# Merged weights and neural hidden layers dealt out among 64-row products in a fused memory, MLP and attention kernel

## The chip, the cores and the metric

The kernel runs on one core of a Trainium2 chip. The metric is the device time of one execution in microseconds (us). All data and all matmuls are float32. The engines are PE (TensorE), DVE (VectorE), ACT (ScalarE), POOL (GpSimd) and SP (SyncE, which here only issues DMAs).

## The reference, cut to what matters

The input x is 4 sequences of 512 rows with 128 features. Four residual layers follow, each on a layer norm of x: a memory layer, a gated layer with weights and activations rounded to a 4-bit grid, an attention layer with its own MLP, and the gated layer again.

```
x = x + memory(ln(x));  x = x + gated(ln(x));  x = x + attention(ln(x));  x = x + gated(ln(x))

memory, per step t (state fH, sH of 64 x 64 and ns of 64):
  pred = (q_t fH + q_t sH) / 2;      u = sigmoid(sum((v_t - pred)^2)) > 0.7
  fH = a_f fH + (1 - a_f) k_t (v_t - k_t fH);   sH = a_s sH + (1 - a_s) [i_t > 0.5] k_t (v_t - k_t sH)
  ns = ns + u (nu_t - ns) 0.1;       o_t = p0 q_t fH + p1 q_t sH + p2 ns
  nu = gelu(v nm_w1^T + nm_b1) nm_w2^T + nm_b2
  out = rmsnorm(o) Wo^T

gated:     h = silu(Q(x) Q(w_gate)^T) * (Q(x) Q(w_up)^T);   out = Q(h) Q(w_down)^T     (Q: blocks of 16, 8 grid values)
attention: q = elu(h wq proj) + 1, k = elu(h wk proj) + 1, causal linear attention over 16 heads of 64, then an MLP with gelu
```

## The kernel before, in words

**Work and stages.** The recurrence of the memory is done in chunks of 128 steps. Two sequences form a pair (`i` = 0, 1); a pair has TT = 8 chunks (`n`), and each has two memories (`m`, fast and slow). For a pair the stages are: norms, keys, queries and values (`memory_inputs`, `gates`); transposes of the keys; the key products k k^T and k q^T (lines 1801 and 1802), whose operands are 64 rows high, and which DVE multiplies with decay masks (`lat`, lines 470 and 473); six levels that invert a triangular matrix by squaring (`level`, k = 0 to 5: PE lines 1506 and 1491, DVE lines 487 and 479, ACT line 1151, POOL line 974); the inverse's block mask and its transposes (`inverse`, PE line 1842); right sides (line 1851); the lower-block products (line 1860, copied out by ACT in `lower_sides`, then line 1869, subtracted by DVE in `lower_rows`), with operands 64 rows high; transposes of the right sides (line 1878, copied by ACT at line 1328); and the carry over the four chunks `c` (lines 1892 to 1916), at whose end DVE decides on surprise.

**Work laid between.** Every engine runs one instruction list written out by hand; engines meet at counting semaphores. Into the lists of the memory pairs are woven: the neural layers (`neural_hidden`, PE line 1474 and Gelu on ACT line 1143; `neural_values`, PE line 1480 and DVE line 461), in the levels that `NEURAL` names; the rounding of the gated layer's weights (pair 0); the memory output of pair 0 (levels 0 and 1 of pair 1); the merging of the attention projections, `merged` (line 1761): for each of eight blocks `p`, wq or wk times the projection, 128 x 128 x 128, result in banks 6 and 7, copied over the weights by ACT; and gated layer 0 (`f` = 0) in pair 1. For that layer DVE scales and rounds the input (`ffn_scaled_down`, `ffn_exponents`, `ffn_rounded`), PE transposes it (`ffn_yT`) and multiplies each of four chunks with the gate and up weights (`gate_up_of`, line 1558) into banks 6 and 7, ACT takes Silu and copies (`gate_up_out`), POOL multiplies (`product`), DVE takes block maxima (`scales`), POOL divides (`scaled`), DVE rounds (`to_grid`), POOL scales up again (`rescaled`), and PE transposes (`turn_hidden`) and multiplies (`down`) between the carry chunks of pair 1. Gated layer 1 starts in the chunks of pair 1 too: `ffn_yT(1)` and four `gate_up_of(1, c)`; behind them on PE stands `attention_yT(0)` and the attention loop over 32 head pairs `p`, which fills the rest of the time.

**Buffers.** Key products use banks 4 and 5 in turn, levels banks 0 to 3 (by n mod 4) and their transposes 4 and 5. Hidden layers, values, merged weights, gate-and-up products and memory output all use banks 6 and 7. The Gelu output of pair 0 lies in `kd` and that of pair 1 in `su`. POOL's `decayed(i)` makes the decayed keys `kd` (line 987) and queries `qTs` (line 990), which ACT waits for ahead of the copies of line 1328, and PE ahead of the carry.

**Order around the change, before.** Pair 0: hidden layers in level 0 and values in level 1; `merged("wqT")` as one block ahead of the lower-block products, `merged("wkT")` as one block behind them. Pair 1: hidden layers in level 2 (they wait for the memory output in the same banks), values in level 3; DVE's `ffn_scaled_down(0)` behind level 2, `ffn_exponents(0)` and `ffn_rounded(0)` behind level 3; the transposes and two gate-and-up products in level 4, two in level 5. POOL does `decayed`, then both `product`, both `scaled`, both `rescaled`. DVE does both `scales` behind `first_rows` and both `to_grid` behind `coefficients`. Chunk 2 has `ffn_yT(1)` and `gate_up_of(1, 0)`, chunk 3 two more, the last stands behind the loop.

## Time and profile before

| | |
|---|---|
| time, median of 3 runs (lowest, highest) | 731.03 us (726.64, 732.18) |
| the profiled execution | 730.36 us, span 728.6 us |
| instructions in the span | 12116 |
| busy share of the span: PE, DVE, ACT, POOL | 85%, 72%, 41%, 32% |
| mean granted clock of TensorE | 0.909 |
| HBM read and written | 5.47 MB, 1.57 MB |

### The profile page before, as it was taken

The numbers are of one execution on the slowest core, as the hardware profiler recorded it, in microseconds if no ns is written. First come the engines' busy times: TensorE is split into PE (matmuls) and PEld (weight loads), VectorE is DVE, ScalarE is ACT, GpSimd is POOL, SyncE is SP. The second block draws the span as 40 slices with busy tenths as digits, with TensorE's granted clock in tenths as the row PEclk, the third lists the DMA queues.
The fourth block names the chain that finished last, engine by engine and source line by source line (L and its number), as shares of the span: only waits on it lengthen the run. The fifth ranks groups of instructions, "written<-read, shape, count | busy, mean of one in ns | idle before, by whom it ended". The sixth has DMA issues, their size and how long they took to land.

```text
span 728.6 us, 12116 instructions
## 1 busy us (share of the span) xinstructions
PE 622.4 (85%) x4239; PEld 511.6 (70%) x4239; DVE 521.5 (72%) x1371; ACT 296.5 (41%) x615; POOL 233.4 (32%) x288
## 2 busy tenths in 40 slices
PE   3999699687877777899999999999999989998554
PEld 2679688466676665688877868797887766986434
DVE  6757954866775786788849948977599388664965
ACT  1424333412433213434464348444743555454341
POOL 1357610554445213442133104211331042112332
PEclk9869977857999678999999999999999999999796
DMA  5400000000000000000000000000000000000000
GB/s 152 177 1 2 1 2 0 1 0 1 1 1 1 1 1 0 1 1 2 2 1 1 2 1 1 1 1 1 1 2 9 7 2 1 1 16 1 1 15 14
DMA packets 7409, 7.81 MB, mean 11 GB/s; under 512 B 1206, under 2 KB 6838, under 8 KB 7222
## 3 DMA queue, kind: packets, MB, share of 16 engines
q1 hardware_dynamic: 7350, 7.04, 3.1%
q8 instruction: 35, 0.57, 0.3%
q14 instruction: 24, 0.20, 0.1%
HBM read 5.47 MB, written 1.57 MB: 10 GB/s over the span
## 4 chain that ended last, share of the span: by engine, by line
PE 58%; DVE 28%; issue 7%; ACT 4%; POOL 2%; DMA 0%; POOLq 0%; DVEq 0%; SPq 0%; ACTq 0%
PE PS L1558 5%; PE PS L1506 5%; PE PS L1669 4%; PE PS L1641 3%; PE PS L1585 3%; PE PS L1611 2%; PE PS L1612 2%; PE PS L1667 2%; PE PS L1618 2%; PE PS L1650 2%; PE PS L1680 2%; DVE LBD L479 2%; PE PS L1491 2%; PE PS L1869 2%; DVE bst L402 2%
## 5 line engine op out<-in xcount | busy, mean ns | idle before, releaser
L1032 POOL TENSOR_TENSOR LBD<-LBD 128x130 f32<-128x130 f32 x32 | 16.7, 521 | 193.7 <-DVE LBD L680 193.7
L1669 PE MATMUL PS<-kT,R 128*128 128x65 f32 x512 | 72.2, 263 | 2.5 <-POOL LBD L1034 2.1
L1669 PEld LDWEIGHTS PS<-kT,R 128*128 128x128 f32 x512 | 67.8, 191 | 8.3 <-issue 7.1
L673 DVE TENSOR_TENSOR R<-PS,w_a 128x512 f32<-128x512 f32 x64 | 41.1, 684 | 41.1 <-PE PS L1641 41.1
L652 DVE SCALAR_TENSOR_TENSOR LAT<-PS,LXc 128x512 f32<-128x512 f32 x64 | 41.1, 684 | 33.7 <-ACT LXc L1219 33.6
L1151 ACT COPY LTb<-PS 128x256 f32<-128x256 f32 x80 | 28.3, 375 | 82.4 <-PE PS L1491 82.2
L1212 ACT ACTIVATE LXc<-PS 128x512 f32<-128x512 f32 x64 | 38.2, 597 | 51.5 <-PE PS L1611 42.3
L1506 PE MATMUL PS<-LXc,LTb 128*128 128x128 f32 (+1 forms) x384 | 55.3, 288 | 0.0
L1506 PEld LDWEIGHTS PS<-LXc,LTb 128*128 128x128 f32 x384 | 52.1, 206 | 4.7 <-issue 3.4
L974 POOL TENSOR_TENSOR LXc<-LBD 128x128 f32<-128x128 f32 x80 | 37.3, 471 | 38.5 <-DVE LBD L479 36.5
L1558 PE MATMUL PS<-w_gu,YTf 128*128 128x352 f32 x128 | 44.5, 473 | 3.1 <-ACT su L1186 1.7
L959 POOL TENSOR_TENSOR nrstd<-nvar,mhalf 128x4 f32<-128x4 f32 (+1 forms) x26 | 25.3, 972 | 61.1 <-DVE nvar L409 60.4
L1491 PE MATMUL PS<-w_a,LBD 128*128 128x128 f32 x160 | 30.9, 291 | 15.0 <-DVE LBD L479 12.5
L1667 PE MATMUL PS<-LBD,LAT 128*128 128x130 f32 x192 | 42.3, 302 | 0.0
L1618 PE MATMUL PS<-w_b,YTa 128*128 128x128 f32 x256 | 35.0, 280 | 5.4 <-DVE LAT L652 5.4
L479 DVE TENSOR_TENSOR LBD<-PS,w_s 128x256 f32<-128x256 f32 x80 | 33.3, 418 | 8.6 <-PE PS L1506 8.5
L487 DVE TENSOR_TENSOR LXc<-LXc,PS 128x128 f32<-128x128 f32 x80 | 22.6, 283 | 23.2 <-PE PS L1506 22.5
L1618 PEld LDWEIGHTS PS<-w_b,YTa 128*128 128x128 f32 x256 | 31.7, 192 | 10.4 <-DVE LAT L652 7.8
L1015 POOL TENSOR_TENSOR su<-sg,su 128x704 f32<-128x704 f32 x16 | 26.7, 1689 | 34.2 <-ACT sg L1190 22.6
L1641 PE MATMUL PS<-LAT 64*128 64x128 f32 x512 | 37.2, 285 | 0.0
L1219 ACT ACTIVATE LXc<-LXc 128x512 f32<-128x512 f32 x64 | 36.5, 621 | 0.1
L1027 POOL TENSOR_TENSOR su<-fb,hs_sc 128x704 f32<-128x704 f32 x16 | 23.2, 1452 | 36.8 <-DVE fb L638 36.8
(273 smaller groups left out, 1553.6 us busy)
## 6 DMA issues: line engine op xcount, KB each, us to landing
w_b<-pack_b SPq DMA_DIRECT2D x1, 3011.0 KB, 12.3
X<-x SPq DMA_DIRECT2D x4, 256.0 KB, 3.6
y<-X SPq DMA_DIRECT2D x3, 256.0 KB, 2.3
w_a<-pack_a SPq DMA_DIRECT2D x1, 322.5 KB, 4.7
zscr<-pows SPq DMA_DIRECT2D x1, 256.0 KB, 2.0
zscr<-YTf SPq DMA_DIRECT2D x1, 256.0 KB, 2.6
decay_t<-zscr SPq DMA_DIRECT2D x4, 64.0 KB, 2.1
y<-X SPq DMA_DIRECT2D x2, 128.0 KB, 1.8
```

Source lines behind the costliest of these rows:

```text
L479: return v.tensor_tensor(LBD[:, n].rearrange("p m (h k) -> p m h k", h=2), spread(compact, 2, 2), spread(w["diag"].rearrange("p (h k) -> p ...
L652: v.scalar_tensor_tensor(to[:, p % 2], bk, 0.0, ex, ALU.max, ALU.add).then_inc(e[n + "_ready"], 1)
L673: v.tensor_tensor(SC[:, p % 2, :, h, :], sc, spread(tri, 1, NT), ALU.mult).then_inc(e["sc_ready"], 1)
L974: g.tensor_tensor(LXc[:, n, :, 0:HB], LBD[:, n, :, 0:HB], LBD[:, n, :, HB:P], ALU.add).then_inc(e["lc_ready"], 1)
L1212: a.activation(low, bk, ACT.Relu, scale=-1.0).then_inc(e[n + "min_ready"], 1)
L1491: ins = t.transpose(bank(4 + n % 2)[:, m * P:(m + 1) * P], LBD[:, n, m, :], ident)
L1506: ins = t.matmul(bank(n % NB)[:, m * P + lo:m * P + hi], LTb[:, n, m, :], LXc[:, n, m, lo:hi], start=True, stop=True)
L1558: ins = t.matmul(gu_bank(f, c, j)[:, 0:NF], YTf[:, c * P:(c + 1) * P], w_gu[:, j * NF:(j + 1) * NF], start=True, stop=True)
L1618: ins = t.matmul(bank(0)[:, c * P:(c + 1) * P], YTa[:, s % 2, c * P:(c + 1) * P], w["wv"][:, head_cols(p)], start=True, stop=True)
L1641: ins = t.matmul(bank(3 + h)[:, c * P:(c + 1) * P], KTp[rows, p % 2, c * P:(c + 1) * P], QT[rows, p % 2, c * P:(c + 1) * P], start=True, s ...
L1667: t.matmul(to, QT[:, p % 2, c * P:(c + 1) * P], KVs[:, p % 2, c - 1], start=True, stop=False, skip_group_check=True)
L1669: ins = t.matmul(to[:, h * DV:(h + 1) * DV], SC[:, p % 2, c, h, :], VV[:, p % 2, c, h, :], start=(c == 0), stop=True, skip_group_check=True)
```

## The change

Eight edits, all of order, place or banks; the work done is the same.

1. The hidden layers of both pairs go from the levels to the key products: pair loop positions n = 2 and 5, into banks 0 and 1 in place of 6 and 7. In pair 1 the wait for the memory output moves from them to the values. On ACT their Gelus stand ahead of all levels. Level 0 gets a wait for the Gelu outputs (n = 0 and 1). The values stay in level 1 of pair 0 and go from level 3 to level 2 in pair 1.
2. `merged("wqT")` is dealt out over the key products of pair 0, one block `p` behind each pair's products, and `merged("wkT")` over the first lower-block products. ACT's copy of the q weights goes ahead of the levels.
3. In SP's queue pack b goes ahead of pack f and two input tiles.
4. DVE of pair 1: `ffn_scaled_down(0)` in the middle of level 2, `ffn_exponents(0)` behind level 2, `ffn_rounded(0)` in the middle of level 3.
5. Transposes of gated layer 0 at the end of level 3, all four gate-and-up products in level 4 (PE and ACT).
6. POOL: both `product(0, k)` and `scaled(0, 0)` ahead of `decayed(1)`, `scaled(0, 1)` behind it.
7. DVE: `scales(0, 0)` behind the inverse masks, `to_grid(0, 0)` ahead of `lower_rows`.
8. Gated layer 1: `ffn_yT(1)` in chunk 3, `gate_up_of(1, 0)` behind chunk 3, the other three behind the loop.

```diff
-        NEURAL = ((0, 1), (2, 3))
+        NEURAL = (1, 2)
@@ SP
+            sp.dma_start(packed["b"][:], pack["b"]).then_inc(s_pack["b"], 16)
             sp.dma_start(packed["f"][:], pack["f"]).then_inc(s_pack["f"], 16)
             for s in range(NQ, B):
                 sp.dma_start(of(X, s), x_of(x_in, s)).then_inc(s_x[s], 16)
-            sp.dma_start(packed["b"][:], pack["b"]).then_inc(s_pack["b"], 16)
@@ DVE
+                        if i == 1 and (k, n) == (2, 3):
+                            ffn_scaled_down(0)
+                        if i == 1 and (k, n) == (3, 3):
+                            ffn_rounded(0)
...
                         if k == 2:
-                            ffn_scaled_down(0)
-                        if k == 3:
                             ffn_exponents(0)
-                            ffn_rounded(0)
                 for n in range(TT):
                     inverse(i, n)
+                if i == 1:
+                    scales(0, 0)
...
                 else:
-                    scales(0, 0)
                     scales(0, 1)
+                    to_grid(0, 0)
                 for n in range(TT):
                     lower_rows(i, n)
                 coefficients(i)
                 if i == 1:
-                    to_grid(0, 0)
                     to_grid(0, 1)
@@ POOL
                 compact(i, 4)
+                if i == 1:
+                    for k in range(NG):
+                        product(0, k)
+                    scaled(0, 0)
                 decayed(i)
...
-                    for k in range(NG):
-                        product(0, k)
-                    for k in range(NG):
-                        scaled(0, k)
+                    scaled(0, 1)
@@ ACT
+                for q in range(NQ):
+                    neural_hidden(i, q)
+                if i == 0:
+                    a.wait_ge(s_mg_psum, 1)
+                    a.copy(wq_p, PS[:, 6:8, :].rearrange("p a n -> p (a n)")).then_inc(s_mg, 1)
                 for k in range(LEVELS - 1):
+                    if i == 1 and k == 4:
+                        gate_up_out(0, 0)
...
+                        if i == 1 and (k, n) == (3, 4):
+                            ffn_yT(0)
+                        if i == 1 and k == 4 and n in (0, 2, 4):
+                            gate_up_out(0, 1 + n // 2)
@@ PE
             def neural_hidden(i, q):
+                t.wait_ge(e["kT_ready"], i * TT + NB + q + 1)
+                t.matmul(bank(q), w_nm[:], YTa[:, q], start=True, stop=True).then_inc(e["nm_psum"], 1)
+
+            def neural_values(i, q):
+                t.wait_ge(e["gn_ready"], i * NQ + q + 1)
                 if i:
                     t.wait_ge(e["x1_ready"], NQ)
+                else:
+                    t.wait_ge(s_mg, 1)
...
                 if k == 0:
                     t.wait_ge(e["lt0_ready"], i * TT + n + 1)
+                    if n < NQ:
+                        t.wait_ge(e["gn_ready"], i * NQ + n + 1)
...
+            def merged(name, p):
+                ins = t.matmul(bank(6 + p // 4)[:, (p % 4) * P:(p % 4 + 1) * P], w[name][:, p * P:(p + 1) * P], w["projbd"],
+                               start=True, stop=True)
+                if p == NP - 1:
+                    ins.then_inc(s_mg_psum, 1)
@@ PE, behind the key products of chunk n
+                    if i == 0:
+                        if n == 0:
+                            t.wait_ge(s_pack["b"], 16)
+                            t.wait_ge(s_nm, 2)
+                        merged("wqT", n)
+                    if n in (2, 5):
+                        neural_hidden(i, n // 5)
@@ PE, levels
-                            if (k, n) == (4, 3):
+                            if (k, n) == (3, 7):
                                 ffn_yT(0)
-                            if (k, n) in ((4, 5), (4, 7)):
-                                gate_up_of(0, (n - 5) // 2)
-                            if (k, n) in ((5, 1), (5, 5)):
-                                gate_up_of(0, 2 + n // 5)
+                            if k == 4 and n % 2:
+                                gate_up_of(0, n // 2)
@@ PE, lower-block products
                 if i == 0:
-                    merged(0, "wqT")
+                    t.wait_ge(s_wt, 2)
                 for n in range(TT):
...
                     ins.then_inc(e["z_psum"], 1)
+                    if i == 0:
+                        merged("wkT", n)
...
-                if i == 0:
-                    merged(1, "wkT")
@@ PE, chunks of pair 1 (ACT alike)
-                        if c == 2:
+                        if c == 3:
                             ffn_yT(1)
-                        if c == 3:
-                            gate_up_of(1, 1)
...
-                        if c == 2:
+                        if c == 3:
                             gate_up_of(1, 0)
-                        if c == 3:
-                            gate_up_of(1, 2)
-            gate_up_of(1, 3)
+            for c in range(1, NT):
+                gate_up_of(1, c)
             attention_yT(0)
```

## Rows read from the trace of the kernel before

**Rows 1.** Page: the engines' busy time, and the issues of DMAs (KB, us to landing)
```profile
PE 622.4 (85%) x4239; PEld 511.6 (70%) x4239; DVE 521.5 (72%) x1371; ACT 296.5 (41%) x615; POOL 233.4 (32%) x288
...
w_b<-pack_b SPq DMA_DIRECT2D x1, 3011.0 KB, 12.3
```

**Rows 2.** Windows, pair 0: length, busy us (instructions) of PE, PEld, DVE, ACT, POOL; clock
```profile
32.90:42.10 9.20, 9.20 (x22) 5.96 (x20) 6.17 (x16) 0.00 (x0) 6.35 (x12) 0.50 0.01 2
42.10:49.90 7.80, 7.80 (x33) 6.73 (x33) 3.30 (x8) 1.12 (x3) 4.17 (x9) 0.50 0.00 0
49.90:53.90 4.00, 3.22 (x22) 2.33 (x21) 2.63 (x5) 2.46 (x7) 2.23 (x4) 1.00 0.00 0
...
61.70:67.60 5.90, 5.64 (x50) 5.24 (x49) 4.56 (x17) 2.81 (x9) 4.66 (x10) 1.00 0.02 6
...
99.40:104.50 5.10, 4.07 (x37) 3.34 (x36) 0.82 (x4) 3.31 (x8) 0.00 (x0) 1.00 0.00 0
104.50:110.80 6.30, 6.30 (x34) 5.97 (x30) 2.97 (x7) 0.55 (x2) 0.00 (x0) 0.50 0.01 3
110.80:114.40 3.60, 3.60 (x18) 3.60 (x18) 2.80 (x9) 0.00 (x0) 0.00 (x0) 0.50 0.00 0
```

**Rows 3.** Windows, pair 1, with the same columns
```profile
152.30:163.10 10.80, 9.80 (x23) 6.27 (x21) 8.09 (x23) 0.00 (x0) 6.54 (x13) 0.50 0.00 0
...
187.00:197.20 10.20, 7.86 (x54) 6.06 (x53) 8.89 (x34) 5.34 (x12) 6.40 (x11) 1.00 0.01 2
195.60:198.90 3.30, 2.58 (x21) 2.17 (x21) 3.18 (x8) 1.87 (x5) 1.49 (x2) 1.00 0.02 5
197.20:205.60 8.40, 7.66 (x67) 7.19 (x66) 6.95 (x24) 2.63 (x8) 3.82 (x10) 1.00 0.00 0
205.50:210.00 4.50, 2.01 (x18) 1.81 (x16) 4.33 (x7) 0.63 (x2) 0.96 (x1) 1.00 0.00 0
205.60:220.00 14.40, 10.23 (x63) 8.72 (x62) 8.94 (x22) 6.24 (x15) 6.55 (x11) 0.88 0.01 1
220.00:226.30 6.30, 6.01 (x42) 5.03 (x40) 2.27 (x9) 1.98 (x5) 6.12 (x4) 1.00 0.00 1
226.30:232.30 6.00, 3.41 (x17) 2.00 (x18) 4.42 (x9) 2.53 (x7) 2.12 (x2) 0.88 0.01 1
...
251.00:259.30 8.30, 3.94 (x18) 3.33 (x17) 8.02 (x18) 1.01 (x4) 2.99 (x2) 0.50 0.00 0
```

**Rows 4.** Timeline of PE, key products and one hidden layer: start us, us
```profile
30.05 0.59 PE L1802 MATMUL PS<-kT 64*128 64x256 f32 x2
30.48 0.59 PE L1801 MATMUL PS<-kT 64*128 64x256 f32 x2
...
46.03 1.91 PE L1474 MATMUL PS<-YTa,w_nm 128*128 128x512 f32 x2
```

**Rows 5.** Timeline of DVE, maskings of two pairs
```profile
30.78 0.69 DVE L470 TENSOR_TENSOR LAT<-PS,decay_t 128x512 f32<-128x512 f32 x1 [2.05 <-PE PS L1802]
...
32.00 0.69 DVE L470 TENSOR_TENSOR LAT<-PS,decay_t 128x512 f32<-128x512 f32 x1
```

**Rows 6.** Timeline of SP's queue, the issue of pack b
```profile
16.45 0.51 SPq L330 DMA_DIRECT2D w_b<-pack_b  x1
```

**Rows 7.** Timeline of ACT, the table load ahead of Silu
```profile
214.79 1.28 ACT L1183 ACT_TABLE_LOAD   x1
```

**Rows 8.** Timeline of POOL, decayed keys and queries of pair 1
```profile
217.81 2.16 POOL L987 TENSOR_TENSOR kd<-kqk,kdcol 128x512 f32<-128x512 f32 x2
220.05 4.77 POOL L990 TENSOR_TENSOR qTs<-kT,pows 64x1024 f32<-64x1024 f32 x2
```

**Rows 9.** Timeline of PE, gate-and-up products of layer 1
```profile
280.71 1.42 PE L1558 MATMUL PS<-w_gu,YTf 128*128 128x352 f32 x4 [0.54 <-ACT su L1186]
...
285.64 1.42 PE L1558 MATMUL PS<-w_gu,YTf 128*128 128x352 f32 x4 [0.99 <-ACT su L1186]
```

48 lines of the change are left out of this document (7 added, 41 removed).

## The prediction

> **What bounds the kernel now.** I read the page first: PE is busy 85% of the span [rows 1], more than any other engine. Busy says nothing of speed, so next come the windows, cut at the limits of the stages, with the granted clock beside the busy time. From 32.9 to 42.1 PE is busy 9.20 of 9.20 us with key products and its granted clock is 0.50, which is 1.2 GHz; it stays there to 49.9 and is 1.00 (2.4 GHz) in 49.9 to 53.9 [rows 2]. The products have operands 64 rows high. The lower-block products of pair 0 show the same: 1.00 in 99.4 to 104.5, then 0.50 in 104.5 to 114.4 [rows 2]. A full-height level keeps 1.00 over 5.9 us [rows 2]. In pair 1 the products run at 0.50 again, and from 251.0 to 259.3 DVE is the busy engine (8.02 of 8.30) and PE waits [rows 3]. So the bound is PE at half clock in pair 0, and PE and DVE in turn in pair 1; the attention loop behind (from 288) isn't touched.
>
> **Prices.** The products of one chunk (called a pair below: two matmuls of 256 columns, four instructions) take 0.86 us at full clock, twice the step from 30.05 to 30.48 [rows 4], and double that, 1.71, at half: 22 instructions in 9.20 us are 0.42 each [rows 2]. DVE's masking of one pair takes 1.22 (30.78 to 32.00) [rows 5]. One neural hidden layer of one sequence is one matmul of 512 columns, shown as two instructions: 1.91 at half [rows 4], so 0.95 at full. One merged block of eight is the 3.60 us of 110.8 to 114.4 at half [rows 2]: 0.45 per product at half, 0.23 at full.
>
> **Part 1, key products of pair 0: 7.0 us gained.** Per pair PE now issues 0.86 + 0.23 = 1.09 us at full clock, less than DVE's 1.22. Pairs 2 and 5 also carry a hidden layer of 0.95, of which some 0.6 each is exposed. Following both engines from 32.1, the last masking ends at 41.9, and PE is free for level 0 at 40.6. A level at full clock takes 5.9 [rows 2]; level 0 has narrower products, the new waits on the Gelu outputs are long met (ACT has nothing else there), and the hidden layers and their Gelus are gone from it. It ends at about 46.5, where before it ended at 53.9: 7.4. The DVE rescaling of the gate weights behind it starts earlier by the same; I take 7.0. The merged weights need pack b; it is moved ahead of pack f and two tiles of X in SP's queue. It took 12.3 us to land [rows 1] from 16.45 [rows 6] and now goes out three issues, about 1.5 us, earlier, so it lands near 27.3, before the first use at 30.4; even a landing at 28.8, as before, would do. Pack f and X are used behind 73 and 91 us, so the move past them costs nothing. Between 7.4 gained and 7.1 lost (clock at half throughout, worked out with the rivals).
>
> **Part 2, lower-block products of pair 0: 7.8 us gained.** The stretch from 97.5 to 114.4 is 16.9 us: two merged blocks (1.9 and 3.6), first products to 104.5, second ones to 110.8 at half clock [rows 2]. The first block has gone to the key products; the second is dealt out one product per pair. First products at full clock take 0.43 a pair, so eight times 0.66 is 5.3; ACT's copies keep up, as the copy of the merged q weights no longer stands among them (seven copies and that one were 3.31 busy). The second products at full clock take half of 6.3, some 3.2, and 0.5 is lost between. Sum 9.1, gain 7.8. Between 0 (all at half: 8 x 1.3 + 6.3 = 16.7) and 8.
>
> **Does the clock hold?** In both stretches it fell while PE ran 64-row operands alone; it was 0.50 with PE wholly busy, so lack of work isn't what it answers to here. It came back behind the full-height hidden layer (46.03) [rows 4]. The change puts full-height matmuls between all the 64-row ones. I judge it 6 to 1 that the clock stays up. The Trainium skill (TensorE: Matmul & The Clock Gate, Why this matters for your kernels) says instead to keep the engine free of idle gaps between bursts, and busyness then gives 2.4 GHz. By that rule a stretch busy 9.20 of 9.20 should have been at full clock already, and filler can't help it: the result is the last rival. The trace disagrees with that rule as the only cause: it has 0.50 in that stretch [rows 2].
>
> **Part 3, key products of pair 1: 1.0 us gained, between -2 and 3.3.** Only the two hidden layers come in, nothing merged. The stretch to 163.1 is 10.8 us at 0.50 [rows 3]. If it stays so, two layers of 1.91 less 1.9 us of PE waits that cover them cost 2. If they lift the clock for a few microseconds, products go at DVE's pace and 3.3 is gained. I take the middle, nearer to gain.
>
> **Part 4, levels 2 to 5 of pair 1: 3.2 us gained.** Before, they take 10.2, 8.4, 14.4 and 6.3 us [rows 3], 39.3 in all. Level 2: the hidden layers (1.9), their table load and stalls of ACT go, the values (1.7) come in, and DVE's scaling block of 3.3 [rows 3] stands behind the fourth pair; PE can run four pairs ahead, so some 1.0 is exposed: 10.7. Level 3: the values go; the exponent part (2.5 of the block of 4.5 [rows 3]) stands ahead of it, the rounding (2.1) in the middle, the transposes (0.5) behind: 9.4. Level 4: the block of 4.5 is gone from its head, all four gate-and-up products are in it; they share two banks with ACT's copies, and the Silu table load of 1.28 [rows 7] is exposed once: 5.9 + 4 x 1.2 + 1.5 = 12.2. Level 5 is bare: 3.8. Sum 36.1. Bounds: -2 (inserted DVE blocks wholly exposed) and 6.
>
> **Part 5, from inverse to first carry of pair 1: 5.8 us gained.** DVE's eight inverse masks took 4.42 us while POOL multiplied; POOL now finishes both multiplications in level 4 and 5, and I give the masks 8 x 0.33 (17 DVE instructions of a bare level took 4.56 [rows 2], 0.27 each): 1.8 saved there, and with the transposes less at half clock 1.9 to the right sides. The decayed queries (4.77 us) and keys (2.16) [rows 8] now stand behind scaled(0, 0) on POOL, which waits for DVE. With masks done at 226 and the scales at 227.5, scaled(0, 0) and then 6.9 us of decaying end near 236; the first to need them is ACT before its copies of the right sides, near 243, so 7 us of slack hide it. If the cover were gone the whole 6.9 would show. DVE has 8.02 us of work between coefficients and first carry [rows 3], two roundings and one set of statistics (1.5): one rounding (3.3, and 0.6 of stall beside POOL's rescaling) moves ahead of the lower rows, where four banks of PSUM cover most of it. Gain 3.9. Together 5.8, bounds 1 and 9. PE, busy only 3.94 of those 8.30, no longer waits for the hidden layer; DVE is what is late next.
>
> **Part 6, start of attention: 5.8 us lost.** The first gate-and-up products of layer 1 were dealt out in chunks 2 and 3; now one is behind chunk 3 and three behind the loop. The carry chain there is DVE's, so nothing is gained. A product and its two copies take (285.64 - 280.71) / 2 = 2.47 us [rows 9]. Before, two of the four were done by the end of chunk 3; now two more cycles follow it, less 0.9 that chunk 3 ends sooner: 2 x 2.47 - 0.9 = 4.0, plus 1.8 as the chunks in front are thin on PE and the first products find half clock. Between 2.5 and 7. attention_yT stands behind them on PE, the attention copy on ACT, and the whole loop behind that.
>
> **Sum.** 7.0 + 7.8 + 1.0 + 3.2 + 5.8 - 5.8 = 19.0. The profiled execution took 730.4 us (span 728.6 and 1.8 around it), 0.7 under the median of the runs shown, well inside what a measurement can tell from no change (about 1%). 730.4 - 19.0 = 711.4; forecast 711.
>
> **Rivals.** *More than that, 704:* part 3 gives 3.3 (2.3 more), the lower-block products of pair 1 keep full clock too (3.2 more) and the gate-and-up chain loses 4.0 (1.8 more). For it: no idle wait as before 255.7. Against: nothing full-height is put among the second products of pair 1. 12 in 100.
> *Pair 1 gives nothing, 718:* the DVE blocks set between pairs stall PE by what they save behind, so parts 3 to 6 net -2 instead of 4.2: 730.4 - 14.8 + 2 = 717.6. For it: level 2 already had PE busy only 7.86 of 10.2 [rows 3]. 18 in 100.
> *Slower, 736:* the clock stays at half among the key products. There each pair costs 1.71 + 0.45 and PE is the bound by 0.9 over DVE's 1.22, so six pairs and two layers take 16.8 instead of 10.3 (6.5 more); level 0 no longer holds the hidden layers (3.4 less) but also loses what lifted the clock at 49.9, and its second half runs at 1.2 GHz (4 more): 7.1 lost. Part 2 gives 0, part 3 loses 2, part 6 loses 5.8, parts 4 and 5 still give 9.0: 730.4 + 5.9 = 736.3. It decides once the granted clock between 33 and 40 reads 0.50. By the rule of the Trainium skill quoted above the time would be this one. 15 in 100.
>
> **Chances.** Forecast 55, more 12, pair 1 nothing 18, slower 15 in 100. Range 702 to 729: from the better case with its bounds to where a half-hearted clock (one of two stretches) ends. Faster by over 1% (below 723.7) 0.82, within 1% 0.12, slower by over 1% 0.06, as even the slow case mostly stays within it.
>
> **What would show it.** In the profile after: granted clock 1.00 from 33 to 50 and through both lower-block loops of pair 0; maskings at a step of 1.22; level 1 begins near 47; PE starts the right-side transposes of pair 0 some 15 us earlier; masks of the inverse in pair 1 without a long one; first carry of pair 1 about 25 us earlier; attention_yT then only 19 earlier, with four gate-and-up products of layer 1 in a row ahead of it. A clock of 0.50 in the key products, or right-side copies of ACT waiting for POOL's decayed queries, would make it wrong.

## The result, and the profile after

The kernel after takes 723.4 us against 731.0 us, medians of eight executions each (722.2 to 725.1 and 726.6 to 736.3); the ratio is 0.9935, 95% interval 0.9908 to 0.9963. In a second comparison it was 0.9891 (0.9856 to 0.9925). The ratios leave disturbed executions out. So it is about 0.9% faster, in the direction that was forecast, and 12 us short of the 711 us. The profiled execution took 723.5 us with a span of 721.7, against 728.6 before: 6.9 us less.

The page, engines' busy time and the landing of pack b:

```profile
PE 617.3 (86%) x4239; PEld 502.9 (70%) x4239; DVE 521.8 (72%) x1371; ACT 297.3 (41%) x615; POOL 233.9 (32%) x288
...
w_b<-pack_b SPq DMA_DIRECT2D x1, 3011.0 KB, 10.4
```

PE does the same 4239 instructions in 5.1 us less busy time [rows 1]. Where it did them, the windows after show (columns as in [rows 2]):

```profile
29.30:42.90 13.60, 13.60 (x54) 8.19 (x53) 8.44 (x22) 2.24 (x5) 7.26 (x13) 1.00 0.00 1
42.90:48.70 5.80, 5.59 (x51) 5.09 (x50) 5.05 (x12) 3.42 (x8) 5.46 (x12) 1.00 0.00 0
93.60:101.50 7.90, 7.90 (x49) 5.61 (x48) 2.54 (x10) 2.83 (x8) 0.00 (x0) 1.00 0.00 0
101.50:105.20 3.70, 3.70 (x35) 3.48 (x33) 2.89 (x7) 0.11 (x1) 0.00 (x0) 1.00 0.00 0
138.70:141.90 3.20, 2.69 (x13) 2.06 (x12) 2.02 (x5) 1.78 (x4) 0.79 (x2) 1.00 0.00 0
141.90:155.50 13.60, 13.60 (x26) 7.17 (x24) 7.89 (x22) 1.37 (x2) 6.33 (x12) 0.50 0.00 0
...
277.60:281.90 4.30, 1.96 (x4) 0.68 (x4) 0.00 (x0) 2.82 (x4) 1.34 (x2) 1.00 0.00 0
281.90:292.10 10.20, 9.14 (x41) 7.55 (x42) 4.16 (x9) 2.23 (x7) 0.99 (x2) 0.50 0.01 2
```

In pair 0 the clock is full through the key products and level 0 (29.3 to 48.7), where it was half for the most part, and through both lower-block loops (93.6 to 105.2), where it was half from 104.5 on. But PE is busy 13.60 of 13.60 in the key products, which the forecast had at DVE's pace. In pair 1 the products come in at full clock and run at 0.50 from 141.9 on; and the first heads of the attention, from 281.9, run at 0.50, where before they had 1.00.

PE's timeline in pair 0's key products shows why it is the bound there: a product of keys starts 0.53 us after the one ahead (30.95, 31.48, 32.01), not 0.43 as in [rows 4], and the merged product takes 0.41 (32.01 to 32.42), not 0.23:

```profile
30.95 0.70 PE L1798 MATMUL PS<-kT 64*128 64x256 f32 x2
31.48 0.59 PE L1799 MATMUL PS<-kT 64*128 64x256 f32 x2
32.01 0.49 PE L1757 MATMUL PS<-w_b 128*128 128x128 f32 x2
32.42 0.70 PE L1798 MATMUL PS<-kT 64*128 64x256 f32 x2
```

A chunk takes 1.47 us at full clock, where the sum of prices was 1.09. In the lower-block loop of pair 0 the merged products come 1.00 us apart, where the sum was 0.66:

```profile
94.16 0.49 PE L1757 MATMUL PS<-w_b 128*128 128x128 f32 x2
94.58 0.65 PE L1858 MATMUL PS<-R,LAT 64*64 64x128 f32 x4
95.16 0.49 PE L1757 MATMUL PS<-w_b 128*128 128x128 f32 x2
```

The gain at each limit between stages is the start of the same PE product (or, on DVE, of the last power of the levels and of W(0), the first subtraction of the carry), before less after. The steps made of it:

| step | forecast | in the profile |
|---|---|---|
| part 1, to the first transposes of level 1 of pair 0 | +7.0 | +4.5 |
| part 2, to the transposes of pair 0's right sides (into gT) | +7.8 | +4.7 |
| carry and gates of pair 0, to the first key product of pair 1 | 0 | +1.4 |
| part 3, key products of pair 1, to its level 0 | +1.0 | -3.3 |
| part 4, levels of pair 1 | +3.2 | +1.9 |
| part 5, from the last power to first carry (W(0)) | +5.8 | +4.9 |
| part 6, to the attention transposes | -5.8 | -3.2 |
| attention transposes to first outputs | 0 | -3.6 |
| the rest | 0 | -0.3 |
| sum | +19.0 | +6.9 (rounded steps add to 7.0) |

One more wait is new in pair 1. On DVE's timeline, the two first grid steps of the gate-up, moved ahead of the lower rows, take 2.38 and 1.59 us (0.52 and 0.53 before, last section), and the lower rows stand behind them; on PE's, the second lower-block products wait 3.47 us for DVE:

```profile
227.72 2.38 DVE L357 TENSOR_SCALAR fm<-sg 128x704 int32<-128x704 int32 x1
230.14 1.59 DVE L358 TENSOR_SCALAR fm<-fm 128x704 f32<-128x704 f32 x1
...
233.62 1.45 DVE L506 TENSOR_TENSOR R<-R,PS 64x256 f32<-64x256 f32 x4
```

```profile
234.19 1.08 PE L1869 MATMUL PS<-LBD,LTb 64*64 64x128 f32 x4 [3.47 <-DVE R L506]
```

The 1.4 us gained between the pairs were not forecast. The second group of key transposes of pair 1 stands there; it took 1.50 us at a granted clock of 1.00, and 2.80 at 0.52 in before. What gave it the clock was not tried by itself.

### The profile page after: what moved, and what is told of

Read it like the earlier page. It is cut to its first block, busy times and chain, and to the rows that moved or that the text cites. A ratio compares the mean times of both kernels' runs of the same rounds, so it can differ in the third digit from the quotient of the medians.

```text
span 721.7 us, 12124 instructions
## 1 busy us (share of the span) xinstructions
PE 617.3 (86%) x4239; PEld 502.9 (70%) x4239; DVE 521.8 (72%) x1371; ACT 297.3 (41%) x615; POOL 233.9 (32%) x288
## 4 chain that ended last, share of the span: by engine, by line
PE 56%; DVE 30%; issue 7%; ACT 4%; POOL 2%; DMA 0%; POOLq 0%; DVEq 0%; SPq 0%; ACTq 0%
PE PS L1559 5%; PE PS L1507 4%; PE PS L1670 4%; PE PS L1642 3%; PE PS L1612 3%; PE PS L1586 3%; PE PS L1613 2%; PE PS L1619 2%; PE PS L1651 2%; PE PS L1668 2%; DVE LBD L479 2%; PE PS L1681 2%; DVE bst L402 2%; PE PS L1798 2%; PE PS L1490 2%
## 5 line engine op out<-in xcount | busy, mean ns | idle before, releaser
L1507 PE MATMUL PS<-LXc,LTb 128*128 128x128 f32 (+1 forms) x384 | 53.1, 280 | 0.0
L1507 PEld LDWEIGHTS PS<-LXc,LTb 128*128 128x128 f32 x384 | 49.3, 198 | 1.8 <-POOL LXc L971 0.5
L1642 PEld LDWEIGHTS PS<-LAT 64*128 64x128 f32 x512 | 31.9, 191 | 5.5 <-issue 5.5
```

The lines of the kernel that those rows point to most:

```text
L1507: ins = t.matmul(bank(n % NB)[:, m * P + lo:m * P + hi], LTb[:, n, m, :], LXc[:, n, m, lo:hi], start=True, stop=True)
L1642: ins = t.matmul(bank(3 + h)[:, c * P:(c + 1) * P], KTp[rows, p % 2, c * P:(c + 1) * P], QT[rows, p % 2, c * P:(c + 1) * P], start=True, s ...
```

## The experiments

All start from the kernel after. Medians stand for the whole; since single kernels moved by some us with the history of the granted clock (more of that below), the verdict on a stage is read from the stage in the profile. Ratios are against the kernel before.

### Changes of operand height (part 1 and 2)

**two_by_two.** Both loops deal the merged products out two at a time:

```diff
-                        merged("wqT", n)
+                        if n % 2:
+                            merged("wqT", n - 1)
+                            merged("wqT", n)
...
-                    if i == 0:
+                    if i == 0 and n % 2:
+                        merged("wkT", n - 1)
                         merged("wkT", n)
```

> The merged blocks go two at a time behind every odd chunk instead of one behind each, in both of pair 0's loops. Theory: the 0.4 us by which a chunk of key products takes longer than its parts (1.47 us against 1.09) is a price for each change between 64-row and 128-row operands; with half the changes half of it goes: 8 x 0.2 us in the key products and 1 to 1.4 us in the z products, together 2.5 to 3.2 us, 720.2 to 721 us, if the clock still holds. Rival: the price belongs to each 64-row or merged product as such, so nothing changes: 723 to 724 us.

721.0 us (720.5 to 724.3), ratio 0.9895 (0.9864 to 0.9927). PE's timeline:

```profile
30.53 0.59 PE L1798 MATMUL PS<-kT 64*128 64x256 f32 x2
30.96 0.59 PE L1799 MATMUL PS<-kT 64*128 64x256 f32 x2
31.48 0.71 PE L1757 MATMUL PS<-w_b 128*128 128x128 f32 x4
32.16 0.67 PE L1798 MATMUL PS<-kT 64*128 64x256 f32 x2
```

Level 0 starts 12.3 us after the first key product (13.4 in after). The step is 0.43 between two key products (30.53, 30.96) and 0.52 from the last one to the merged ones (31.48). Two chunks without hidden layer take some 2.6 us instead of 2.95, and the lower-block part, from its first product at 93.17 to the start of gT at 103.43, takes 10.3 us instead of 11.6. So the price hangs on changes; the first theory's 2.5 to 3.2 us came as 2.4.

**half_height.** The merged products contract over 64 of 128 rows, so the merged weights lack half of their sum:

```diff
-w[name][:, p * P:(p + 1) * P], w["projbd"],
+w[name][0:HB, p * P:(p + 1) * P], w["projbd"][0:HB],
```

> The merged products contract over the first 64 rows alone; so the merged weights lack half of their sum, and all else is as after. Theory: what holds the clock in pair 0's key products is the height of the merged products' operands; with 64 rows everywhere the granted clock falls to 0.50 within 29.3 to 42.9 us although the same instructions run, and level 0 starts 2 to 6 us later; the price for a change of height, 0.4 us a chunk, is seen to go wherever the clock is full. Rival: the number of products and the time without a gap decide; the clock stays at 1.00 and level 0 starts at the same 42.9 us, or up to 3 us sooner if the changes of height cost and are gone.

One execution, 728.1 us. The timeline of PE, that of DVE, and the windows of the key products and of the lower-block part:

```profile
34.28 0.38 PE L1757 MATMUL PS<-w_b 64*128 64x128 f32 x2
34.50 0.59 PE L1798 MATMUL PS<-kT 64*128 64x256 f32 x2
34.93 0.59 PE L1799 MATMUL PS<-kT 64*128 64x256 f32 x2
35.37 0.38 PE L1757 MATMUL PS<-w_b 64*128 64x128 f32 x2
```

```profile
34.48 0.69 DVE L470 TENSOR_TENSOR LAT<-PS,decay_t 128x512 f32<-128x512 f32 x1 [1.08 <-PE PS L1799]
...
35.70 0.69 DVE L470 TENSOR_TENSOR LAT<-PS,decay_t 128x512 f32<-128x512 f32 x1
```

```profile
28.40:40.50 12.10, 11.89 (x54) 8.61 (x53) 9.06 (x22) 2.45 (x6) 6.82 (x12) 1.00 0.01 1
91.40:109.40 18.00, 18.00 (x82) 14.28 (x81) 5.48 (x17) 2.94 (x8) 0.00 (x0) 0.61 0.00 0
```

With one height, the chunk from 34.28 to 35.37 takes 1.09 us, the forecast's sum to the hundredth, and the steps are 0.43 and 0.22. The 0.38 us by which after's 1.47 exceeds it is the price of two changes of height. The stretch gains less than eight times that: level 0 starts 12.1 us after the first key product, 13.4 in after, for now DVE sets the pace with maskings 1.22 us apart. My other expectation was not tested in the key products: the clock stayed at 1.00, but the two hidden layers among them are still 128 rows high, and the expectation overlooks them. In the lower-block part, where the merged products had been the only tall ones, it did fall, to a mean of 0.61.

### Who holds the clock in pair 0

**merged_back.** Both merged weights go back to their blocks of eight, and ACT's copy of the q weights with them; the hidden layers stay between the key products:

```diff
-                        merged("wqT", n)
...
                 if i == 0:
+                    t.wait_ge(s_pack["b"], 16)
                     t.wait_ge(s_wt, 2)
+                    for p in range(NP):
+                        merged("wqT", p)
...
-                    if i == 0:
-                        merged("wkT", n)
...
+                if i == 0:
+                    t.wait_ge(s_mg, 1)
+                    for p in range(NP):
+                        merged("wkT", p)
```

> The merged weights alone go back to where they were (two blocks of eight, before and behind the lower-block products of pair 0); the neural layers and all else stay as after. Theory: the merged blocks are what keeps TensorE's clock full beside 64-row products, so pair 0's key products and its level 0 fall back to 0.50; with the two hidden layers at half clock added, level 0 starts 3 to 4 us later than after's 42.9 us, level 1 8 to 9 us later than 48.7 us, and the lower-block part costs its 4.2 to 4.7 us again: 733 to 737 us, slower than the kernel before itself. Rival: the merged blocks only fill gaps and the clock of level 0 does not depend on them; then only the lower-block part goes back, 727 to 729 us.

725.9 us (721.1 to 733.6), ratio 0.9911 (0.9882 to 0.994). Neither theory. The windows:

```profile
29.30:40.30 11.00, 9.88 (x36) 5.93 (x36) 7.80 (x20) 1.97 (x5) 6.82 (x12) 1.00 0.01 1
...
93.90:104.10 10.20, 9.17 (x82) 8.29 (x82) 5.46 (x13) 3.85 (x9) 0.00 (x0) 1.00 0.01 2
127.60:139.00 11.40, 7.09 (x34) 5.79 (x33) 7.83 (x9) 4.33 (x10) 8.24 (x4) 0.50 0.00 0
139.00:161.10 22.10, 22.10 (x41) 12.36 (x42) 11.08 (x29) 2.91 (x5) 9.09 (x16) 0.50 0.00 0
```

The clock was full through the key products with the hidden layers alone among them, and level 0 started at 40.3 us, 2.6 us sooner than after. It was full in the lower-block part with nothing among its products, in the same order as in before, where it fell to 0.50 at 104.5 us [rows 2]. Pair 0 came to its first carry product 1.3 us sooner than after; the median is worse for what came later: from 127.6 to 161.1 us the clock was half, 33.5 us on end.

**neural_back.** The other half: in pair 0 the hidden layers (on ACT their Gelus) go back into level 0, the merged products stay.

```diff
-                    if n in (2, 5):
+                    if i == 1 and n in (2, 5):
                         neural_hidden(i, n // 5)
...
+                        if i == 0 and k == 0 and n in (3, 6):
+                            neural_hidden(i, n // 6)
```

> In pair 0 alone the neural hidden layers go back into level 0; the merged blocks stay between the key products. With merged_back (hidden layers alone there: clock 1.00, level 0 at 40.3 us) this is the other half of a pair. Theory 1: any 128-row products among the 64-row ones will do, so the merged blocks alone hold 1.00 as well; level 0 starts about 2.1 us sooner than after's 42.9 us and its two hidden layers then cost it as much: 722.5 to 724.5 us, as after. Theory 2: the hidden layers (512 columns each) are what holds the clock; without them it falls to 0.50 within the key products, level 0 starts 3 us or more later than in after, 727 to 731 us.

723.4 us (722.9 to 724.8), ratio 0.9906 (0.9872 to 0.9939); level 0 starts 11.8 us after the first key product (13.4 in after), and 29.5 to 41.3 us is at a granted clock of 0.99. As theory 1 had it: with either kind of tall product alone pair 0 had its clock. That the products are the cause does not follow yet. In pair 1 of after the hidden layers alone stand among the key products, as in pair 0 of merged_back, and the clock there was 0.50.

**z_back.** Only the second merged weight returns to its block:

```diff
-                    if i == 0:
-                        merged("wkT", n)
...
+                if i == 0:
+                    for p in range(NP):
+                        merged("wkT", p)
```

> Only the second merged weight goes back behind the lower-block products of pair 0, in one block; the first stays among the key products. Theory: with merged_back the clock stayed at 1.00 there without any merged block between the products, so the interleaving gives no clock; the price for changes of height goes (lower-block loop 5.3 us rather than 8.0), the block costs 1.7 to 2 us behind it, gT starts 0.5 to 1.5 us sooner after the right sides than the 16.0 us of after: 721.5 to 723.5 us. Rival: the interleaving keeps the clock; without it lower-block products and block run at 0.50 as in the kernel before, gT starts 19 us or more after the right sides, 726 to 729 us.

729.8 us (721.2 to 731.3, ten executions), ratio 0.9962 (0.993 to 0.9995), beside 0.9891 for after in the same comparison: some 5 us slower. The one profiled took 721.2 us and had the clock in this part:

```profile
88.20:93.60 5.40, 5.40 (x34) 5.28 (x33) 3.48 (x13) 0.37 (x1) 1.41 (x2) 0.67 0.00 0
93.60:103.20 9.60, 9.27 (x82) 8.36 (x82) 7.26 (x20) 2.94 (x8) 0.00 (x0) 1.00 0.01 2
```

From the right sides (88.20) to gT (103.16) it needs 15.0 us where after needs 16.0, though its right sides ran in part at half clock. From the first lower-block product on, at full clock in both, it is 9.6 against 11.6. So dealing the products out costs 2.0 us where the clock holds anyway; but the median sides with the rival. The mean granted clock was 0.929 in the profiled execution and 0.916 in six of the other nine, which took 729.8 to 731.3 us. That they lost it in this part is argued, since none of them was profiled.

**All profiles side by side.** Mean granted clock from the first product of a stretch to the next stage, in the 18 profiled executions of this document:

| stretch | products of 128 rows among it | profiles | clock |
|---|---|---|---|
| key products, pair 0 | none | before | 0.63 |
| | merged, hidden or both | the 17 others | 0.99 to 1.00 |
| key products, pair 1 | none | before, pair1_back | 0.60 |
| | hidden | 11 | 0.50 to 0.59 |
| | hidden and fillers (next part) | 5 | 1.00 (three), 0.92, 0.50 |
| lower-block part, pair 0 | none | before | 0.67 |
| | none | merged_back, z_back, four_m | 1.00 each |
| | none (merged of 64 rows) | half_height | 0.61 |
| | merged | 13 | 1.00 |

In the lower-block part a block of eight merged products stands behind the stretch's short ones where none are among them. Merged products of full height, dealt out, went with a full clock each time. Without them, one and the same order of products is found at either clock.

### Pair 1's key products (part 3)

**pair1_filler, filler_early.** One product without use behind each chunk, or behind the first three (`n < 3`):

```diff
                         merged("wqT", n)
+                    else:
+                        t.matmul(bank(7)[:, 0:P], ident, w["tri"],
+                                 start=True, stop=True)
```

> One matmul of 128 rows and 128 columns without use (its result goes to bank 7, which nobody reads) is added behind each chunk of pair 1's key products, as pair 0 has its merged blocks there. Theory: the clock falls to half in these products (0.50 from 141.9 to 155.5 us, TensorE never idle) for what the 64-row products do to it and not for idleness; with the filler it stays at 1.00, as in pair 0, a chunk takes 1.47 us rather than 1.7, and the hidden layers about 1.0 rather than 2.07 us each: 3 to 5 us faster, 718.5 to 720.5 us, although TensorE does more. Rival: the engine's busyness decides, it is busy already, so the clock stays at half and the eight extra matmuls cost at least 8 x 0.11 to 8 x 0.43 us: 724 to 727 us.

> The filler matmul of the run with one behind each chunk of pair 1's key products is kept only behind chunks 0 to 2; chunks 3 to 7 have none. In half_height the clock came in full into pair 0's products and stayed full although every operand had 64 rows, and in after it came in full into pair 1's and fell after 3.2 us. Theory: 64-row products hold a full clock but do not win it back, and what lets it fall is the gap ahead of them; then three fillers at the start are enough, 1.00 up to level 0, which starts 14 to 15.5 us after the first key product (15.4 us with eight fillers, 20.4 us with none). Rival: the products need the filler all along; the clock falls a few chunks after the last filler, and level 0 starts 17 to 19 us after the first key product.

With eight: 720.4 us (719.4 to 728.8), ratio 0.9897 (0.9839 to 0.9955). With three: one execution, 720.1 us. Windows of the one with eight, then of the one with three:

```profile
138.30:153.70 15.40, 15.21 (x58) 9.00 (x58) 11.09 (x29) 3.24 (x7) 8.61 (x15) 1.00 0.00 0
```

```profile
138.70:150.60 11.90, 10.51 (x39) 6.17 (x38) 8.72 (x23) 3.19 (x7) 5.68 (x10) 1.00 0.00 0
150.60:155.00 4.40, 4.28 (x10) 2.00 (x10) 2.36 (x7) 0.00 (x0) 3.42 (x7) 0.68 0.00 0
```

Eight more products, and level 0 starts 15.4 us after the first key product instead of 20.4: 5.0 us for work that computes nothing. Three give 16.3 us, between the theory's 14 to 15.5 and the rival's 17 to 19: the chunks behind the last filler, one hidden layer among them, ran at full clock too, with PE waiting for DVE between them, and the clock went only behind 150.6, with the sums of the neural layer. The rival (busyness decides) fails in what it said of the filler, and after has PE busy 13.60 of 13.60 at 0.50. But the filler did two things at once: it put 128 rows between the short products, and it filled the wait that PE has before the clock falls (busy 2.69 of 3.20 us from 138.7 to 141.9 in after). No run has fillers of 64 rows, so which of the two held the clock is not shown. Downstream, the eight-filler kernel was 6.2 us ahead of after at gT of pair 1 (231.55 against 237.76) and only 2.3 at the attention transposes (273.74 against 276.06): stages behind it met another clock than in after (0.67 from 265.0 to 273.7 us, in the gate-up products of layer 1; after had 1.00 from 270.0 to 281.9).

**pair1_back.** Pair 1's neural layers, first feed-forward input and its gate-up return to levels 2 to 5 on PE, ACT and DVE:

```diff
-        NEURAL = (1, 2)
+        NEURAL = (1, 3)
...
-                    if n in (2, 5):
+                    if i == 0 and n in (2, 5):
                         neural_hidden(i, n // 5)
...
+                        if i == 1 and k == 2 and n in (3, 6):
+                            neural_hidden(i, n // 6)
...
-                            if (k, n) == (3, 7):
+                            if (k, n) == (4, 3):
                                 ffn_yT(0)
```

> In pair 1 alone the two neural layers, the first feed-forward input and its gate-up go back to levels 2 to 5 as before; pair 0 and all else stay as after. Theory: the hidden layers cost 2 x 2.07 us among key products at half clock, more than the 2 x 0.5 to 1 us that they cost in level 2 at full clock, so level 0 of pair 1 starts about 4 us sooner after its first key product than in after (16.3 us instead of 20.4), the levels take 1 to 3 us longer, and the whole gains 1 to 3 us: 720.5 to 722.5 us. Rival: levels 2 to 5 lose the 3.2 us that the move was forecast to give and DVE sets their pace again, so it comes out at the same 723 to 725 us or slower.

724.0 us (722.5 to 731.0), ratio 0.9924 (0.9901 to 0.9947). The products and sums took 17.1 us to level 0, the levels 59.7 instead of 57.8. The theory had the second right and the first too rosy (16.3). The inverse behind them was slower again, and from first key product to first carry product it is 102.9 us in both kernels. Moving pair 1's layers is worth about nothing while the clock is half there.

### Grid order and the start of the attention (parts 5 and 6)

**grid_back.** The grid order of pair 1 goes back on POOL and DVE:

```diff
-                if i == 1:
-                    for k in range(NG):
-                        product(0, k)
-                    scaled(0, 0)
                 decayed(i)
...
-                    scaled(0, 1)
+                    for k in range(NG):
+                        product(0, k)
+                    for k in range(NG):
+                        scaled(0, k)
...
-                if i == 1:
-                    scales(0, 0)
...
+                    scales(0, 0)
                     scales(0, 1)
-                    to_grid(0, 0)
...
+                    to_grid(0, 0)
                     to_grid(0, 1)
```

> The orders of the gate-up grid in pair 1 go back: GpSimd's products and first scaling behind its decays, VectorE's scales and first grid step behind first_rows and coefficients; all else as after. Theory: this order gave the 4.9 us of the step from inverse to first carry (forecast 5.8), so the first carry product of pair 1 comes 4 to 6 us later than 241.6 us, and the end by as much: 727 to 729.5 us. Rival: the 3.5 us for which TensorE waits at 234.2 us for VectorE, whose grid steps are stretched beside GpSimd's, eat the gain, and the old order is only 0 to 2 us slower: 723.5 to 725.5 us.

734.4 us (730.3 to 738.0, ten executions), ratio 1.0051 (1.0022 to 1.008); after, in the same comparison, had 0.9891. Undone, this part takes back the whole gain of the change and more. The first carry product of pair 1 (L1888) starts 8.2 us later than in after (L1890):

```profile
249.10 0.87 PE L1575 MATMUL PS<-w_a,su 128*128 128x128 f32 x3 [4.36 <-issue]
249.77 1.06 PE L1888 MATMUL PS<-St,kT 128*128 128x128 f32 x4
```

```profile
240.97 0.85 PE L1577 MATMUL PS<-w_a,su 128*128 128x128 f32 x3
241.62 1.15 PE L1890 MATMUL PS<-St,kT 128*128 128x128 f32 x4
```

That is more than the order was worth against before: from the last power of the levels to W(0), DVE needs 33.3 us in before, 28.4 in after and 35.8 here. POOL's decayed queries and products (213.7 to 222.1 us) lie beside most of DVE's eight inverse masks here, and these take 6.9 us (4.5 in before, 2.8 in after). The forecast of 5.8 is to be held against the 4.9.

**gateup_back.** The first gate-up products of layer 1 return to chunks 2 and 3 of the carry (PE; ACT alike):

```diff
-                        if c == 3:
+                        if c == 2:
                             ffn_yT(1)
+                        if c == 3:
+                            gate_up_of(1, 1)
...
-            for c in range(1, NT):
-                gate_up_of(1, c)
+                            gate_up_of(1, 2)
+            gate_up_of(1, 3)
```

> The last step of the change is undone: the second feed-forward input goes back to chunk 2 of pair 1's carry and the first gate-up products to its chunk 3. Theory: in the kernel after, three gate-up cycles moved behind the last carry chunk (3.2 us between W(0) of pair 1 and the attention transposes) and the half clock that follows them (0.50 from 281.9 to 292.1 us, 3.6 us lost up to the first output transposes) both come of this move, so undoing it gives 5 to 7 us: 716 to 718 us against 723.4, with a granted clock of 1.00 at the start of the attention. Rival A: only the three cycles come back, the clock there stays half: 720 to 721 us. Rival B: the fitting of gate-up work between the chunks delays the carry by as much as it saves: 722 to 724 us.

720.7 us (719.6 to 721.7), ratio 0.9876 (0.9855 to 0.9898). Its attention transposes start at 272.54 us, 3.5 sooner than after's, and its first outputs 3.5 sooner as well: rival A. The half clock behind (0.53 from 279.4 to 289.4 us) is not this move's doing.

**attn_filler.** Twelve products without use where PE waits 3.35 us ahead of the first value projection:

```diff
             project(0)
+            t.wait_ge(e["pf_ready"], NPAIR * TT)
+            for _ in range(12):
+                t.matmul(bank(5)[:, 0:P], ident, w["tri"],
+                         start=True, stop=True)
             project_values(0)
```

> Twelve matmuls of 128 rows and 128 columns without use (into bank 5) stand between the first two projections of the attention and its first value projection, where TensorE waits in after and the clock then is 0.50 from 281.9 to 292.1 us. Theory: that gap is what takes the clock away; with it filled the clock is 1.00 there, the value projections, scores and states take half their time, and the first output products start 2.5 to 3.6 us sooner: 719.5 to 721 us. Rival: the clock is already lost by the thin work of the carry and the waits ahead of the attention, 0.50 stays, and the fillers cost up to 12 x 0.1 us: 723 to 725 us.

720.5 us (719.7 to 721.4), ratio 0.9865 (0.9844 to 0.9887). The window up to the first outputs:

```profile
278.40:288.80 10.40, 9.23 (x68) 6.96 (x67) 4.55 (x10) 6.01 (x11) 1.68 (x4) 1.00 0.01 2
```

Full clock, and the outputs start at 288.85 instead of 292.85; 3.6 of these 4.0 us come behind the attention transposes. Theory right in that filling the wait was enough to have the clock. That the wait is what takes it away is not shown: before has the same wait at the same place, and the clock stayed:

```profile
293.80 1.16 PE L1618 MATMUL PS<-w_b,YTa 128*128 128x128 f32 x8 [3.35 <-DVE LAT L652]
```

```profile
293.80:299.50 5.70, 5.70 (x42) 4.12 (x42) 3.36 (x8) 1.92 (x5) 1.07 (x3) 1.00 0.01 3
```

### Clock from execution to execution

**shift.** Eight products without use ahead of pair 0's key products:

```diff
+                if i == 0:
+                    t.wait_ge(e["kT_ready"], 1)
+                    for _ in range(8):
+                        t.matmul(bank(4)[:, 0:P], ident, w["tri"],
+                                 start=True, stop=True)
                 for n in range(TT):
```

> Eight matmuls of 128 rows and 128 columns without use stand ahead of the first key product of pair 0 (8 x 0.21 = 1.7 us, or 0.9 us as far as they cover a wait); nothing else is touched, so all later work comes that much later in unchanged order. Theory 1: the clock is decided anew from stretch to stretch by what TensorE happens to be doing then, so stages switch clock when they merely come later; some stage differs from after by 2 us or more in length at another granted clock, and the whole differs from 723.4 + 0.9 to 1.7 us by 2 us or more, either way. Theory 2: each stage has the clock that its own work earns; all stages keep their lengths, 724.3 to 725.1 us.

724.9 us (722.1 to 730.2, ten executions), ratio 0.998 (0.9926 to 1.0034), beside a median of 730.1 for before. Six executions came at 724.3 to 725.3 us, as theory 2 had it, one at 722.1, three at 727.5 to 730.2, as theory 1 allows. The profiled one took 730.2: level 0 of pair 0 starts 1.74 us late, level 0 of pair 1 5.8 us late, with the clock half from 131.7 to 164.8 us.

**after_again.** The same kernel as after, no edit.

> The kernel after, unchanged, against the kernel before once more, in more rounds and on whichever chip comes. Theory 1: the clock is decided by moments that differ from execution to execution, so single executions fall in groups some us apart, as those of before did beside the last four runs (718.97 to 737.33 us at mean granted clocks of 0.929 to 0.900), and time follows the mean granted clock; the median of after is within 2 us of 723.4. Theory 2: after keeps to 722 to 725 us in every execution, and its gain of 7 us is a fixed property of the two programs.

724.4 us (722.4 to 727.5, nine executions), ratio 0.9891 (0.9856 to 0.9925). The profiled one took 727.5 us:

```profile
128.90:139.80 10.90, 6.16 (x29) 4.88 (x29) 7.41 (x7) 3.83 (x9) 8.24 (x4) 0.50 0.00 0
139.80:162.00 22.20, 22.20 (x42) 12.39 (x43) 11.08 (x29) 2.91 (x5) 9.12 (x16) 0.50 0.00 0
```

In the execution profiled first the key transposes of pair 1 had the clock back and the products lost it at 141.9; here it stayed half from 128.9 on, and the products took 22.1 us to level 0 instead of 20.4. So theory 2 is out in its strict form, though after scatters little (5 us). Before scattered more: its thirteen executions beside the four-edit kernels ran from 719.0 us at a mean clock of 0.929 to 737.3 us at 0.900, and its 26 beside this run from 725.1 us (0.920) to 737.0 (0.900). One program, and its time follows the clock that it was granted.

### The edits together

**four, four_m, four_again.** `four` has gateup_back, pair1_filler, two_by_two and attn_filler; `four_m` has merged_back's blocks instead of two_by_two; `four_again` is `four` once more. Their diffs are those above.

> Four edits together that gained 2 to 4 us each alone: gate-up back between the carry chunks, a filler behind each chunk of pair 1's key products, merged blocks two at a time, twelve fillers ahead of the first value projection of the attention. Theory: they sit in different stages but for the first and last, which meet at the start of the attention, so 8 to 10 us of their sum of 11 remain: 713.5 to 715.5 us. Rival: gains upstream are lost again where a later stage comes at another moment and finds the clock at half, as with pair1_filler (6.2 us ahead at its gT, 2.3 us ahead at the attention transposes); then 717 to 720 us, no better than one edit alone.

> As the run with four edits, but the merged blocks stand where they stood in the kernel before (two blocks of eight) rather than two at a time among the products; the hidden layers hold the clock of the key products, as merged_back showed. Theory: pair 0 comes 1.3 us sooner at its first carry product than after (merged_back's 108.9 against 110.2 us), about 1 us less than with two at a time (107.6 us); pair 1's filler now makes up for the half clock that merged_back met there: 714 to 717 us. Rival: the blocks beside the lower-block products are needed to hold the clock there or in the carry: 718 us or more.

> The run with four edits again, in more rounds: its executions fell in two groups, 706 to 708 and 722 to 723 us. Theory: the groups are two histories of the granted clock (mean 0.944 to 0.947 against 0.924), not chance of one chip; both come again, the faster in at least a third of the executions, and every execution is at or below 724 us. Rival: the fast ones were an accident; all executions are at 720 to 724 us, no better than after or the single edits.

| kernel | median us | lowest, highest | ratio (interval) |
|---|---|---|---|
| four | 715.0 | 706.0, 722.8 | none given |
| four_m | 714.3 | 707.4, 726.3 | 0.9693 (0.9644 to 0.9741) |
| four_again | 714.3 | 706.3, 722.1 | 0.9681 (0.9617 to 0.9745) |

By these ratios some 3% faster than before and 2% faster than after (0.9681 over 0.9891); they stand for the lower of two groups. In four_again three of six executions were at 706.3 to 711.4 us (mean clock 0.945 to 0.947), three at 717.3 to 722.1 (0.926 to 0.929), so both groups came again, and by its median of all six the kernel still beats both before (731.4) and after (724.4). The medians are where the theories of four and four_m had them, but between the two groups, where none of the executions lies near them. Windows of `four`, in an execution of 707.6 us:

```profile
136.40:152.20 15.80, 15.62 (x62) 9.36 (x62) 11.08 (x29) 3.29 (x6) 8.65 (x16) 1.00 0.00 0
267.70:292.10 24.40, 22.24 (x168) 17.66 (x167) 17.52 (x42) 11.42 (x21) 11.91 (x10) 1.00 0.00 1
```

and of `four_again`, in one of 722.1 us:

```profile
126.90:136.00 9.10, 6.16 (x29) 4.93 (x29) 5.59 (x4) 3.78 (x8) 6.62 (x4) 0.50 0.00 0
136.00:164.40 28.40, 28.40 (x57) 15.59 (x57) 11.09 (x29) 2.91 (x5) 9.10 (x16) 0.50 0.00 0
```

The first has pair 1's key products and the attention's start at full clock. In the second the clock was half before the products began, the fillers didn't bring it back, and with them at half clock the products took 28.5 us to level 0. Fillers held a clock that was there (the first); here they did not restore one.

## Why the prediction was wrong

The direction was right, and so was the bound named for pair 0, PE at half clock; the size was not: 19.0 us forecast, 6.9 found. By its own steps:

**Does the clock hold?** Right in what it said of pair 0: 1.00 from 29.3 to 48.7 us and in both lower-block loops, and so in every profile with merged products of full height dealt out. The reason was too strong. Short products alone also kept a full clock (7.7 us of the lower-block part in z_back), and tall ones among them did not bring it back in pair 1 (the hidden layers in after, the fillers in four_again). Nor did the prediction's row show that the hidden layer brought it back: in before, products of 128 rows ran from 42.13 us on, and the clock rose near 49.9 [rows 2]. What I read as the fixed clock of a kind of product is one of two histories that the same stage can have. The rule weighed there (the Trainium skill, TensorE: Matmul & The Clock Gate, Why this matters for your kernels: leave no idle gaps) fits attn_filler, where a filled wait of 3.35 us gave 1.00 in place of 0.50; it doesn't fit before, which had this wait and kept 1.00, nor after's 141.9 to 155.5 us, busy throughout and at 0.50.

**Prices, and with them parts 1 and 2.** This is the term that failed first: a chunk was summed as 0.86 + 0.23 = 1.09 us from rows in which equal products follow each other, and DVE's 1.22 was to set the pace. Between products of 64 and of 128 rows 0.38 us more is paid per chunk, and at 1.47 PE is the bound. Level 0 starts 13.4 us after the first key product, for the forecast's 11.1 (29.5 to 40.6). half_height has 12.1, so 1.3 of the 2.3 us go by the changes of height. The other 1.0 stands at the two hidden layers, each of which was to be exposed by 0.6 us: in half_height DVE waits 1.08 and 1.15 us for PE there. At level 1 the gain is 5.3 us at its first product and 4.5 at its first transposes, for which PE waits until DVE is through with the rescaling of the gate weights; 0.4 had been allowed for that. In part 2 the pitch is 1.00 for 0.66, 2.7 in eight, against 3.1 short; z_back shows 2.0 of it as the cost of dealing out. Together the two parts miss 5.6 of the 12.1 us, and 3.3 are shown to be the changes of height.

**Part 3** gave -3.3, outside its own bounds of -2 and 3.3, and missed by 4.3 us. The step that failed is the middle taken between two cases: the layers did not lift the clock (0.51 behind the first 3.4 us in before, 0.50 in after), so the case "it stays so" came, and it cost 3.3 and not 2. The two hidden layers take PE 2.00 us each, and of the waits that were to cover them (1.9 us forecast) only one of 1.0 went; 0.5 stayed, ahead of the first layer. pair1_back confirms it: without them the stretch is 17.1 us, as in before, for 20.4. That the stretch can have the full clock, and is then 15.4 us long, pair1_filler shows.

**Part 4** gave 1.9 for 3.2: level 3, with the rounding in its middle, took 10.1 us for the 9.4 forecast, level 4 12.6 for 12.2 (rival "pair 1 gives nothing" in a weak form). **Part 5** gave 4.9 for 5.8, right in kind: the masks took 2.8 us (2.6 forecast), and grid_back loses the whole of the gain. What was put too low is the rounding moved ahead of the lower rows: DVE is at it from 227.7 to 233.6 us, 5.9 us for the 3.9 counted (3.3 and 0.6 of stall), and PE waits 3.47 us for it. **Part 6** cost 3.2 for 5.8, confirmed by gateup_back's 3.5: two cycles were counted well, the half clock that I added wasn't there (1.00 from 270.0 to 281.9 us). It came behind them, in the attention loop, of which the prediction said that it isn't touched: 3.6 us lost, in attn_filler regained.

**Rivals.** None came as written. "Pair 1 gives nothing" is nearest: parts 3 to 6 net 0.3 (1.9 + 4.9 - 3.3 - 3.2), then 3.6 go at the attention. The slower one, half clock in the key products, didn't happen in pair 0. Two figures of the prediction don't add up, neither by much of the sum: part 2's terms (5.3, 3.2 and 0.5) make 9.0 and not 9.1, and the 10.3 us from which the slower rival starts come from no row; part 1's own stretch, 32.1 to 40.6, is 8.5.

**Still open.** What decides at a given moment whether short products keep the clock: no run here separates height, filled waits and the moment at which they come. Whether z_back's slower executions lose it in the lower-block part wasn't profiled. And since the kernel before scatters with its clock and was profiled once, some of the 6.9 us, stage by stage, may be the history of the executions compared.

## What to carry to other kernels

Before you price an interleaving, look for rows in which unequal products follow each other; prices from runs of equal ones were 0.38 us a chunk too low here, and dealing out in twos halves the number of changes. Such a price costs in full only where its engine is the bound: eight times 0.38 made 1.3 us here, for DVE's pace stood behind it. Don't carry a stage's granted clock of one profile into a forecast as if the stage owned it: give every stage in which PE is the bound, or nearly, both clocks, also those behind the change that it only moves. And where a stage sits at half clock although PE is busy, or behind a short wait, a few products without use are a cheap trial.
